# A transposed-attention layer: the second product of the depthwise rows of v goes from ScalarE and an accumulating transfer to VectorE

**Profile.** The page is one execution under the profiler, slowest core; times in us unless marked ns, Lnnn a source line. Parts: engine busy times, 40 slices in busy tenths (PEclk is TensorE's granted clock), DMA queues, the critical chain, the costliest instruction groups (busy, mean ns, idle before and its releaser), DMA issues.

```text
span 1935.1 us, 16396 instructions; the slowest of 8 cores (1899.3 to 1935.1 us)
## 1 busy us (share of the span) xinstructions
PE 1433.9 (74%) x5602; PEld 708.4 (37%) x5602; DVE 1573.6 (81%) x1143; ACT 1068.8 (55%) x2313; POOL 160.2 (8%) x177
## 2 busy tenths in 40 slices
PE   0003789898889989888999988887558586867676
PEld 0002235354444544444454444443223232322332
DVE  6775689999999999999988999996798656857750
ACT  0002567778767867776776777866455334334321
POOL 0000001000000000000000000000002111112111
PEclk9999999999999999999788999998878888878888
DMA  9996645436454543644553564347698999999998
GB/s 306 334 332 162 150 106 136 93 87 141 110 103 93 132 97 82 147 109 86 111 117 79 110 131 98 79 108 183 150 251 215 250 260 255 272 257 274 274 258 223
DMA packets 178786, 327.00 MB, mean 169 GB/s; under 512 B 10352, under 2 KB 151472, under 8 KB 167440
## 3 DMA queue, kind: packets, MB, share of 16 engines
q1 hardware_dynamic: 131904, 196.72, 36.0%
q0 software_dynamic: 30672, 104.08, 28.6%
q10 hardware_dynamic: 16128, 25.17, 4.1%
HBM read 183.32 MB, written 50.34 MB: 121 GB/s over the span
## 4 chain that ended last, share of the span: by engine, by line
PE 30%; DMA 29%; ACT 22%; DVE 9%; issue 5%; SPq 4%; ACTq 0%; POOL 0%; POOLq 0%; DVEq 0%
DMA v_rows<-conv_mem 12%; PE psum L488 9%; PE psum L511 9%; DMA result<-second_mem 7%; DVE conv_mem L1037 7%; DMA u_mem<-x_k 6%; PE psum L493 5%; ACT ao_main L732 5%; ACT u_mem L688 5%; ACT second_mem L763 5%; PE psum L541 4%; ACT qk_mem L711 3%; SPq L343 2%; ACT ao_rest L732 2%; ACT result L745 2%
## 5 line engine op out<-in xcount | busy, mean ns | idle before, releaser
L1037 DVE SCALAR_TENSOR_TENSOR conv_mem<-u_mem,taps,conv_mem 128x1024 f32<-128x1024 f32 (+1 forms) x782 | 1248.8, 1672 | 9.6 <-ACT u_mem L688 8.8
L488 PE MATMUL psum<-x_ring,w_main 128*128 128x512 f32 (+1 forms) x1104 | 440.2, 647 | 165.4 <-ACT u_mem L688 147.5
L688 ACT ACTIVATE u_mem<-psum,u_bias 128x512 f32<-128x512 f32 x382 | 241.4, 686 | 248.7 <-PE psum L493 245.8
L488 PEld LDWEIGHTS psum<-x_ring,w_main 128*128 128x128 f32 (+1 forms) x1104 | 138.7, 172 | 353.4 <-issue 158.8
L493 PE MATMUL psum<-x_ring,w_rest 64*128 64x512 f32 (+1 forms) x1104 | 246.6, 661 | 0.0
L511 PE MATMUL psum<-u_mem,pair_diag 128*128 128x512 f32 x384 | 185.7, 637 | 33.3 <-ACT qk_mem L711 33.3
L541 PE MATMUL psum<-qk_mem 128*96 128x192 f32 x1024 | 187.9, 346 | 23.0 <-ACT qk_mem L711 23.0
L763 ACT ACTIVATE second_mem<-u_mem,taps 128x1024 f32<-128x1024 f32 (+1 forms) x114 | 168.4, 1508 | 42.3 <-DMA result<-second_mem 42.3
L541 PEld LDWEIGHTS psum<-qk_mem 128*96 128x96 f32 x1024 | 174.5, 174 | 43.1 <-ACT qk_mem L711 26.9
L732 ACT ACTIVATE ao_main<-conv_mem 128x256 f32<-128x256 f32 x448 | 181.4, 426 | 0.2
L533 PEld LDWEIGHTS psum<-ident,conv_mem 128*128 128x128 f32 x1152 | 126.2, 143 | 130.4 <-issue 100.2
(11 more groups left out here) (102 smaller groups left out, 953.4 us busy)
## 6 DMA issues: line engine op xcount, KB each, us to landing
u_mem<-x_k SPq DMA_DIRECT2D x23, 2048.0 KB, 20.0
x_ring<-x_k SPq DMA_DIRECT2D x34, 1024.0 KB, 7.0
result<-second_mem POOLq DMA_DIRECT2D x34, 1024.0 KB, 7.5
x_ring<-x_v SPq DMA_DIRECT2D x18, 1024.0 KB, 13.8
x_ring<-x_k SPq DMA_DIRECT2D x68, 256.0 KB, 7.9
result<-second_mem POOLq DMA_DIRECT2D x34, 512.0 KB, 4.9
logits_mem<-second_mem POOLq DMA_DIRECT2D x32, 512.0 KB, 7.5
v_rows<-conv_mem SPq DMA_DIRECT2D x16, 1024.0 KB, 16.3
```

The costliest lines, as they stand in the source:

```text
L488: pe.matmul(to, w_main[:, col:col + width], x_ring[:, x_set % 2, s:s + 3:2, :], start=True, stop=False)
L688: ins = act.activation(rows, bank, ACT.Identity, bias=u_bias[:, i:i + 1])
L1037: dve.scalar_tensor_tensor(acc, u[m][:, (g + dy) % 4, :, dx:dx + W], taps[:, i, k:k + 1], before, ALU.mult, ALU.add).then_inc(taps_done[m], 1)
```

**Starting point.**

| What | Value |
|---|---|
| Measured time, median of 3 | 1925.45 us |
| Profiled execution, slowest core's span | 1935.1 us (cores 1899.3 to 1935.1) |
| Busy: DVE, PE, ACT, POOL | 1573.6, 1433.9, 1068.8, 160.2 us |
| L1037, depthwise taps on VectorE | 864 instructions, 1403.5 us |
| L763, second products on ScalarE | 114 ACTIVATEs of 128x1024 and other forms, 168.4 us |
| Transfers of all queues | 327.00 MB, mean 169 GB/s |

**Reference program.**

```python
# x is (2, 192, 256, 256) float32, 8 heads
xn  = group_norm(x, 32)
qkv = einsum('oc,bchw->bohw', qkv_w, xn)            # 192 -> 576 channels
qkv = conv3x3_depthwise(qkv, dw_w, padding='SAME')  # nine taps per channel
q, k, v = split(qkv, 3, axis=1)                     # each viewed as (b, 8 heads, 192, 8192)
attn = softmax(l2norm(q) @ l2norm(k).T * temperature)
out  = einsum('oc,bchw->bohw', proj_w, attn @ v)
return x + out
```

**Change tried.** For v0 and v_rest ScalarE makes only the product of tap 0, nothing is accumulated by a transfer, and VectorE does taps 1 to 8. The k and q tiles stay as they were. Waits that protected the buffers of the second products of v are dropped with them. Uses of `tap_count(r, k)` become `tap_count(m, r, k)` all through; those lines and the removal of unused buffer choices are cut here.

```diff
-FIRST_ON_DVE = 2
-ON_DVE = len(TAPS) - FIRST_ON_DVE
-def tap_count(r, k):
-    return ON_DVE * r + k - FIRST_ON_DVE + 1
+FIRST_ON_DVE = {m: 2 if m in STAGE1 else 1 for m in NAMES}
+def tap_count(m, r, k):
+    return (len(TAPS) - FIRST_ON_DVE[m]) * r + k - FIRST_ON_DVE[m] + 1
...
@@ gpsimd
-            for r in range(2):
-                for m in STAGE2:
-                    add_second(m, r)
             for r in range(ROWS2 + 1):
-                if r + 2 < ROWS2:
-                    for m in STAGE2:
-                        add_second(m, r + 2)
                 for n in projected_in(r):
...
@@ scalar
             def begin_products(tiles, r):
                 for m in tiles:
                     first_tap(m, r)
-                    if m == tiles[0]:
+                    if m == "k0":
                         second_tap(m, r)
...
-                else:
-                    act.wait_ge(second_added["v_rest"], DMA * AFTER_SOFTMAX)
...
-                if r == ROWS2 - 2:
-                    act.wait_ge(second_added["v0"], DMA * ROWS2)
-                elif r:
+                if r and r != ROWS2 - 2:
                     act.wait_ge(proj_ready, 3 * (r if r < ROWS2 - 1 else r - 1))
...
                     begin_products(STAGE2, r + 2)
-                    end_products(STAGE2, r + 2)
...
@@ vector
-                if k == FIRST_ON_DVE:
+                if k == FIRST_ON_DVE[m]:
                     before = first(m, r)
-                    dve.wait_ge(second_added[m], DMA * (r + 1))
+                    if m in DVE_TILES:
+                        dve.wait_ge(second_added[m], DMA * (r + 1))
+                    else:
+                        dve.wait_ge(first_made[m], r + 1)
...
-                order = [(m, k) for k in range(FIRST_ON_DVE, len(TAPS)) for m in STAGE2]
+                order = [(m, k) for k in range(FIRST_ON_DVE["v0"], len(TAPS)) for m in STAGE2]
```

More of the change, by code:

```diff
@@ L66 @@
 RING_OF = {v: k for k, v in USED_BY.items()} | {m: m for m in STAGE1}
-FIRST_ON_DVE = 2
-ON_DVE = len(TAPS) - FIRST_ON_DVE
-def tap_count(r, k):
-    return ON_DVE * r + k - FIRST_ON_DVE + 1
-AFTER_SOFTMAX = 4
+FIRST_ON_DVE = {m: 2 if m in STAGE1 else 1 for m in NAMES}
+def tap_count(m, r, k):
+    return (len(TAPS) - FIRST_ON_DVE[m]) * r + k - FIRST_ON_DVE[m] + 1
 DVE_TILES = ["k0", "q0", "k_rest"]
@@ L221, in conv_preact_core @@
                      "v0": qk_mem[:, 2 * HEADS * W:].rearrange("p (s w) -> p s w", s=8), "v_rest": conv_mem[:, 32:36]}
[L222 to L229, removed]
+        second = {"k0": second_mem[:, :, :], "q0": second_mem[:, 0:4], "k_rest": second_mem[:, 4:8]}
         def first(m, r):
@@ L270, in conv_preact_core @@
         first_made = {m: sem(f"first_made_{m}") for m in first_mem}
-        second_made = {m: sem(f"second_made_{m}") for m in first_mem}
-        second_added = {m: sem(f"second_added_{m}") for m in first_mem}
+        second_made = {m: sem(f"second_made_{m}") for m in DVE_TILES}
+        second_added = {m: sem(f"second_added_{m}") for m in DVE_TILES}
         taps_done = {m: sem(f"taps_done_{m}") for m in NAMES}
@@ L346, in store_v0 @@
             def store_v0(r):
-                sp.wait_ge(taps_done["v0"], tap_count(r, LAST))
+                sp.wait_ge(taps_done["v0"], tap_count("v0", r, LAST))
                 sp.dma_start(v_rows[r, 0:P], conv["v0"][r % 2]).then_inc(v_stored["v0"][r % 2], DMA)
             def store_v_rest(r):
-                sp.wait_ge(taps_done["v_rest"], tap_count(r, LAST))
+                sp.wait_ge(taps_done["v_rest"], tap_count("v_rest", r, LAST))
                 for half in range(2):
@@ L362, in load_v @@
                 if r == 0:
-                    sp.wait_ge(taps_done["k_rest"], tap_count(ROWS1 - 1, LAST))
+                    sp.wait_ge(taps_done["k_rest"], tap_count("k_rest", ROWS1 - 1, LAST))
                 elif r == 1:
@@ L416, in add_second @@
                 pool.wait_ge(second_made[m], r + 1)
-                pool.dma_start(first(m, r), second(m, r), accum_op=ALU.add).then_inc(second_added[m], DMA)
+                pool.dma_start(first(m, r), second[m], accum_op=ALU.add).then_inc(second_added[m], DMA)
             def add_input(r):
@@ L517, in convolved @@
                 if m in DVE_TILES:
-                    pe.wait_ge(taps_done[m], tap_count(r, LAST))
+                    pe.wait_ge(taps_done[m], tap_count(m, r, LAST))
                 if m == "q_rest":
@@ L674, in take_u @@
                                 step, k = ROWS1 - 1, 5 if before == ROWS1 else LAST
-                            act.wait_ge(taps_done[tile], tap_count(step, k))
+                            act.wait_ge(taps_done[tile], tap_count(tile, step, k))
                     act.wait_ge(u_ready, f + 1)
@@ L722, in square @@
                 if m in DVE_TILES:
-                    act.wait_ge(taps_done[m], tap_count(r, LAST))
+                    act.wait_ge(taps_done[m], tap_count(m, r, LAST))
                 if m == "q_rest":
@@ L743, in first_tap @@
                     tile, step = (m, r - 1) if r else (RING_OF[m], ROWS1 - 1)
-                    act.wait_ge(taps_done[tile], tap_count(step, FIRST_ON_DVE))
+                    act.wait_ge(taps_done[tile], tap_count(tile, step, FIRST_ON_DVE[tile]))
                 act.activation(first(m, r), u[m][:, g % 4, :, 0:W], ACT.Identity, scale=taps[:, i, 0:1]).then_inc(first_made[m], 1)
@@ L751, in second_tap @@
                     before = [("q0", r), ("k_rest", r)]
-                elif m in ("q0", "k_rest"):
+                else:
                     before = [("k0", r + 1)]
-                elif m == "v0":
-                    before = [("v_rest" if r <= 2 else "v0", r)] if r else [("q0", ROWS1), ("k_rest", ROWS1)]
-                else:
-                    before = [("v0", r + 1)] if r < 2 else [("v_rest", r)]
-                    if r == 2:
-                        used(act, "k_rest", ROWS1 - 1)
                 for tile, steps in before:
@@ L762, in second_tap @@
                         act.wait_ge(second_added[tile], DMA * steps)
-                act.activation(second(m, r), u[m][:, g % 4, :, 1:1 + W], ACT.Identity, scale=taps[:, i, 1:2]).then_inc(second_made[m], 1)
+                act.activation(second[m], u[m][:, g % 4, :, 1:1 + W], ACT.Identity, scale=taps[:, i, 1:2]).then_inc(second_made[m], 1)
             def begin_products(tiles, r):
@@ L812, in take_step @@
                     first_tap("v0", 0)
-                elif r + 1 == ROWS1:
-                    end_products(STAGE2, 1)
                 take_u(groups[2])
-                if r + 2 == ROWS1:
-                    second_tap("v0", 0)
                 take_pixels("q0", r, (0, 1))
@@ L826, in take_step @@
                     square("q0", r)
-                if r + 2 == ROWS1:
-                    end_products(STAGE2, 0)
                 take_u(groups[4])
@@ L866, in take_attended @@
                 if r == ROWS2 - 1:
-                    act.wait_ge(taps_done["v0"], tap_count(r, FIRST_ON_DVE))
+                    act.wait_ge(taps_done["v0"], tap_count("v0", r, FIRST_ON_DVE["v0"]))
                 elif r:
                     act.wait_ge(a_stored, DMA * r)
-                else:
-                    act.wait_ge(second_added["v_rest"], DMA * AFTER_SOFTMAX)
                 for j in fills:
@@ L897, in take_out @@
                     for m in STAGE2:
-                        act.wait_ge(taps_done[m], tap_count(1, FIRST_ON_DVE))
+                        act.wait_ge(taps_done[m], tap_count(m, 1, FIRST_ON_DVE[m]))
                 for g in range(3):
@@ L911, in _ @@
                     begin_products(STAGE2, 2)
-                    end_products(STAGE2, 2)
                     continue
@@ L1032, in tap @@
                 else:
-                    dve.wait_ge(taps_done[m], tap_count(r, k - 1))
-                if dx == 0 and (dy == 2 or r == 0) or (k == FIRST_ON_DVE and r == 0):
+                    dve.wait_ge(taps_done[m], tap_count(m, r, k - 1))
+                if dx == 0 and (dy == 2 or r == 0) or (k == FIRST_ON_DVE[m] and r == 0):
                     dve.wait_ge(u_evac, u_count(g + dy, m))
@@ L1042, in _ @@
                     for dx in range(3):
-                        if 3 * dy + dx >= FIRST_ON_DVE:
+                        if 3 * dy + dx >= FIRST_ON_DVE[m]:
                             tap(m, 0, 3 * dy + dx)
             for r in range(1, ROWS1):
-                for k in range(FIRST_ON_DVE, len(TAPS)):
+                for k in range(FIRST_ON_DVE["k0"], len(TAPS)):
                     for m in DVE_TILES:
@@ L1090, in _ @@
             for r in range(ROWS2):
-                order = [(m, k) for k in range(FIRST_ON_DVE, len(TAPS)) for m in STAGE2]
+                order = [(m, k) for k in range(FIRST_ON_DVE["v0"], len(TAPS)) for m in STAGE2]
                 if r == ROWS2 - 1:
-                    order = [(m, k) for m in STAGE2 for k in range(FIRST_ON_DVE, len(TAPS))]
+                    order = [(m, k) for m in STAGE2 for k in range(FIRST_ON_DVE["v0"], len(TAPS))]
```

**Estimate beforehand.** Transfers were taken to bound the rows of v, then VectorE: about 350 us of work plus 51 of taps, about 400, with waits about 435 against 485. 1925 less 50 was given as 1876 us, range 1850 to 1908.

**Outcome.** The edit saved 4.7% of the run time.

The changed kernel takes 1836.98 us (median of four runs) against 1922.39 us for the kernel before: the ratio is 0.9527, with a 95% interval of 0.9489 to 0.9566, so about 4.7% faster, 85 us by the medians and some 90 us by the ratio. The forecast was 1876 us, with a range of 1850 to 1908 us: the direction was right, the gain came out 1.7 to 1.8 times as large as the 50 us forecast.

What follows compares the result with a forecast made beforehand.

Steps and rivals of the forecast that it cites:

- That the transfers set the pace and VectorE waits for the stores: Rows of v after about 1,400 us: DMA share 1.04 to 1.08; VectorE's longest wait, for stores of v, 119.3 us.
- That one tap more on each tile costs 58 us for 16 rows and VectorE becomes the limit: Rows of v: added taps take 3.6 us a row; VectorE then needs 29 us a row, DMA about 26.
- 30 to 40 us of waits that stay, because stores, loads and results still share the engines: Rows of v from 1,400 us: remaining VectorE waits, raising its time from about 400 to about 435 us.
- DMA's need, 26 us a row: Rows of v: about 34 us a row now; without the transfers, about 8 us a row, DMA needs about 26.
- 485, 435 and 50: From 1,400 us to the last taps: 485 us before, about 435 after, so about 50 us saved.
- for which I had counted nothing: First two rows of v: 7 us of added taps, set against the lost wait for the accumulation; nothing counted.
- which I had expected to stay: From the last tap to the end: the tail was taken to stay as it was.
- the last tap at 1,885 us: End of the rows of v before the change: the taps were put as ending near 1,885 us.
- The time on the other side, 1970 us if the waits are latency of one queue's order and do not shrink: Rows of v: store waits stay, 58 us of taps come on top, less accumulation waits; about 1970 us; chance of slower 0.06.

**Why the prediction was right in its direction and too small.**

**The main cause.** The accumulating transfers of v loaded the 16 DMA engines, so that SyncE's queue ran a row late and its stores of v released VectorE's buffers late: VectorE waited 119.3 us for them before and not at all after. Put back alone in the changed kernel, without VectorE waiting for them, transfers of the same size and kind took the time from a ratio of 0.9527 to the kernel before to 0.9888 (0.9740 to 1.0036), about three quarters of the gain; cut to 128 KB each in the kernel before, with every product and wait kept, they gave 0.9539 (0.9439 to 0.9640), practically the whole gain. The Trainium skill, in "DMA: Bandwidth & Descriptors", section "Issuing engines are not separate DMA queues", says that transfers from any issuing engine end on the same 16 engines and interleave. The runs agree: transfers on GpSimd's queue slowed stores on SyncE's (a 512 KB store of the result took 19.1 us to landing in the kernel before, 9.6 us after and 20.6 us with the transfers put back alone), and the loads of x moved to GpSimd's queue brought no clear gain (ratio 1.0116, 0.9955 to 1.0276).

**That the transfers set the pace and VectorE waits for the stores: right.** The 119.3 us of waits for stores went when those transfers went, and VectorE is busy 50.00 of each 50 us from 1450 to 1750 us.

**That one tap more on each tile costs 58 us for 16 rows and VectorE becomes the limit: right, a little too dear.** VectorE has no idle time left in the rows, and a row of eight taps takes 27.7 us (1447.86 to 1475.53 us in the chain of waits after), not 29. The sum of mean durations overstates taps that alternate between two tiles, as they overlap slightly in the records. When the last row does one tile after the other, the same taps stand further apart; the chain of waits of the kernel after (start, us) shows:

```profile
1755.77 2.36 DVE conv_mem L1007
1758.15 2.36 DVE conv_mem L1007
1760.54 2.36 DVE conv_mem L1007
...
1773.67 1.30 DVE conv_mem L1007
1775.00 1.30 DVE conv_mem L1007
```

2.38 and 1.33 us make 3.71 us a pair, against 27.7 / 8 = 3.46 us when they alternate.

**"30 to 40 us of waits that stay, because stores, loads and results still share the engines": the step that failed.** None stayed: VectorE waited for nothing in the rows, on any of the eight cores. I had taken it that transfers at a share of about 1 must still hold VectorE up now and then. In the kernel after, a store of v was issued 4 us after its row was done and took 13.9 us to land (median), well before its buffer was needed one row of 27.7 us later. How close this was is shown by the kernel with tap 1 left out altogether: there VectorE needs 24.2 us a row, but the other work allowed one only about every 27.6 us once the buffers were in use, and VectorE waited again, 29.4 us in all. So VectorE and the rest lay almost level, and that the waits vanished whole and not in part is also luck. My estimate of DMA's need, 26 us a row, was a little low. With the two so close I should have let VectorE's floor stand as the middle of the range.

**The sums, from the timelines of the slowest cores.** In the kernel before, VectorE's last 14 rows began at 1398.14 us and ended with this piece:

```profile
1398.14 2.35 DVE L1037 SCALAR_TENSOR_TENSOR conv_mem<-u_mem,taps,qk_mem 128x2048 f32<-128x2048 f32 x1
...
1846.45 23.41 DVE L1037 SCALAR_TENSOR_TENSOR conv_mem<-u_mem,taps,conv_mem 128x2048 f32<-128x2048 f32 x13
```

In the kernel after they began and ended so:

```profile
1391.81 2.35 DVE L1007 SCALAR_TENSOR_TENSOR conv_mem<-u_mem,taps,qk_mem 128x2048 f32<-128x2048 f32 x1
...
1755.77 27.12 DVE L1007 SCALAR_TENSOR_TENSOR conv_mem<-u_mem,taps,conv_mem 128x2048 f32<-128x2048 f32 x15
```

The 14 rows took 471.7 us before and 391.1 us after, 80.6 us less; the forecast had 485, 435 and 50. Of that, 14 more taps on each tile are +48 us (14 x 3.46), and VectorE's waits before, 119.3 us for stores and 8.8 us for evictions, are -128 us. Against the 435 us the 391.1 are 44 less: the 30 to 40 us of waits, and some 9 us of taps and of VectorE's other work reckoned too dear (344 us before, not 350, and 48, not 51). The rows began 6.3 us earlier, for which I had counted nothing, and from the last tap to the end it took 54.2 us in place of 65.2, which I had expected to stay; together with the 80.6 us that makes the 98 us between the two spans (the timed medians lie 85 us apart). What shortened the tail was not tried apart. It took 46.5 to 54.2 us on the eight cores after, and 55 to 68 us in the kernels in which VectorE still waited in the rows (the kernel before, the transfers put back, small transfers, tap 1 left out). I had also put the last tap at 1,885 us; it ended at 1869.86. And 1925 less 50 is 1875, not 1876.

**The time on the other side, 1970 us if the waits are latency of one queue's order and do not shrink: its mechanism was half there.** SyncE's queue did run late by its order, one row behind. But the waits did not stay: they went with the accumulating transfers, 119.3 us of them. To take the loads of x out of that queue and keep every byte gained little: with the loads on GpSimd's queue the time was 1922.41 us, with the loads on ScalarE's about 1908 us, though VectorE's waits for the stores fell to 7.5 us there; it waited for ScalarE in their place, 84.4 us.

**What stays open.** The second products and the dependency are worth little: the kernel before with small transfers (0.9539) and the kernel with tap 1 left out (0.9464) differ by less than a per cent, within their intervals. That the size of the transfers counts is shown by the small ones; whether plain transfers of the same bytes would cost as much as accumulating ones was not tried. Nor was an order of SyncE's queue in which the stores of v go ahead of the result's, so how much a better order could gain with every byte kept is open beyond the two moves of the loads of x.

**What to carry to other kernels.**

Where the busiest engine waits for stores and the transfers fill the engines, work that moves from a transfer to that engine can be free: add its time to the engine's own, compare with what the other transfers allow, and take the larger of the two as the middle of the forecast. In this case no reserve of waits was needed on top. Ask of a late store when it could have been issued: here it was issued 34 us after its row was done, and neither the engine that waited nor the line that issued it was the cause. To move an issue to another queue need not help as long as the bytes are the same: on ScalarE's queue the blocking came along, on GpSimd's it did not, and neither gained more than about 1%.

**What the runs showed of the hardware that was not expected.**

- The DMA share stood slightly over 1 both with 33.36 MB on the software queue (1.04 to 1.08) and with 11.80 MB (1.09 to 1.10), while the time to landing of the result's 512 KB stores halved, from 19.1 to 9.6 us. The share did not tell of the relief. Nor does the time to landing measure the engines alone: the stores of v took 16.5 us before and 14.2 after, and the result's stores 6.0 us with all accumulating transfers in place and the loads of x moved to ScalarE's queue.
- An issue can hold its queue for long: two 128 KB stores of the result took 11.9 us on SyncE with the accumulating transfers and 3.4 us without (means of 1500 to 1740 us), but 2.6 us with them once the loads of x were on ScalarE's queue; two 256 KB loads of x took 11.7 and 10.8 us on SyncE, 2 to 14 us on ScalarE and about 2.4 us on GpSimd. The same section of the Trainium skill's "DMA: Bandwidth & Descriptors" calls the sequencer's time to start a transfer usually small beside the transfer itself; in the kernel before it was nearly of the same size (11.9 us for the two 128 KB stores, against 16.5 us, the median time to landing of such a store).
- VectorE's taps in place, each behind its own predecessor, cost 3.71 us a pair, and 3.46 us when two tiles alternate. The Trainium skill, "VectorE: DVE Perf Modes", section "The DRAIN you can't avoid", tells of eight copies that took the same time with a semaphore after each and with one after the last only, so that the semaphore cost nothing extra there. No run here takes a semaphore away; what the trace shows for taps, each directly behind the one whose result it needs, is about 0.25 us a pair more than for alternating tiles, and whether the semaphore or the dependency costs it is open.
- TensorE's granted clock in the rows of v, between its two levels of 1.2 and 2.4 GHz on average, was 0.80 to 0.89 of full speed in the six stretches of 50 us from 1450 to 1750 us before, with TensorE busy 29 to 44 us of 50, and 0.93 to 0.97 in the same stretches after, with 41 to 46 us busy. The attention's products took 444 to 455 ns each before and 400 to 404 ns after.
